# An attention kernel on one core: value products paired by step instead of two groups behind, and a reordered SP queue

## The chip, the core and the metric

The kernel runs on one core of a Trainium2 chip. The metric is the device time of one execution in microseconds. TensorE is called PE here, its weight loads PEld, VectorE DVE, ScalarE ACT, GpSimd POOL, and SyncE, which issues most transfers, SP.

## What is computed

One transformer layer over x of shape (2, 2048, 256) in float32: causal attention with 16 heads of 16 columns, of which each head has two softmaxes that are blended by a gate, then a layer norm, a gated feed-forward part with 768 hidden columns, and another layer norm.

```python
std_attn = softmax(where(mask, -inf, q @ k.T * scale))
std_out  = std_attn @ v
geo_attn = softmax(where(mask, -inf, (read_lines @ J_write.T) * inc_scale))   # 6 components each
geo_out  = geo_attn @ geo_v
combined = (1 - gate) * std_out + gate * geo_out
x = layernorm(x + combined @ out_w + out_b)
x = layernorm(x + (silu(x @ wg.T) * (x @ wu.T)) @ wd.T)
```

## The kernel before

There are three parts: projections (to about 278 us), attention (`attend`, to about 1419 us), and the feed-forward part with both norms (`finish`). Only `attend` is touched.

**Items.** `attend` works through 16 items, one for each of the 2 batches and 8 pairs of heads. One item covers 2048 queries in four query tiles of 512. Keys come in blocks of 128. `STEPS` lists, for each query tile `qt`, the work in steps. A step off the diagonal has two groups, each with one key block against 512 queries. At the diagonal there is one step of two groups (512 and 384 queries) and then, as the last step of the tile, one step with a single group (two key blocks, of 256 and 128 queries). This makes 20 steps and 36 groups an item. In this document the groups are numbered h = 0 to 35; the single-group steps are at h = 2, 9, 20 and 35, the last of each query tile (`LAST_OF`).

**One group.** For group h PE makes the transposed scores of both kinds for both heads into PSUM: G(h), the geometric ones (L1037), then D(h), the dot-product ones (L1043). ACT takes the exponential of each (L1218, `prob<-ex`); `ex` has two slots, so the scores of a unit can be written only when the exponential two units earlier is done (`ex_done`): G(h) needs the exponential of G(h-1), and D(h) that of D(h-1). POOL zeroes the masked triangle in diagonal groups (L1005). Then PE multiplies by the values: PV(h), L1132, which accumulates into the one PSUM bank `pv` over a query tile. `prob` has 8 slots, so ACT's units of group h also wait for PV(h-4) (`pv_done`).

**Lag.** PE's program for group h is: G(h); the dot-product maxima tiles of a later part (`max_tiles_of`, `mx`, L1075); D(h); then PV(h-2), always two groups behind (`BEHIND = 2`); and then, at h = 30 and h = 9 (`TURN`), the turn: PE transposes the row maxima (L1109) that DVE has just finished (`negm`, L1277).

**After the turn.** DVE copies the transposed maxima to `mrow` (L1296). SP writes them as extra rows into the query operands (`rows`, L895), where the scores of a later part read them: the EARLY rows, turned at h = 30, are needed by G(0) of the next item (`m_in[EARLY]`), the LATE rows, turned at h = 9, by G(21).

**Taking a tile.** After the last PV of a query tile, DVE copies `pv` to `on` (`take`, L1304). PE may begin the next tile's PV only after it (`on_ready`). DVE's program has the take of a tile two groups behind its last group: at h = 4, 11, 22, and 1 of the next item.

**SP's queue.** SP's program is in order, and waits in it hold what follows. For item `it` it is: store of the last tile of item it-1; loads 0 to 5 of the operands of item it+2; store of tile 0; LATE rows; store of tile 1; loads 6 to 17; the values of item it+2; store of tile 2; EARLY rows for item it+1; loads 18 to 23. Loads 0 to 11 are dot-product operands of 128 KB each, 12 to 23 geometric ones of 48 KB each; a store is 256 KB, the values are 1024 KB, the EARLY rows are 4 transfers of 6 KB. The stores' own waits are on `on_ready`, those of `rows` on `mrow_ready`.

Of the kernel before, what the change touches and what calls it, by code (L numbers as in the profile page):

```python
# [49 lines left out]
ITEMS = B * PAIRS_OF_HEADS  # L50
NKB = T // P
NQT = T // CH
# [13 lines left out]
NSET = 3  # L66
# [14 lines left out]
STEPS = steps()  # L81
NSTEP = len(STEPS)
# [4 lines left out]
PV_AT = {x: n for n, x in enumerate(PVS)}  # L87
# [5 lines left out]
FIRST_OF = {qt: min(s for s, x in enumerate(STEPS) if x[0] == qt) for qt in range(NQT)}  # L93
LAST_OF = {qt: max(s for s, x in enumerate(STEPS) if x[0] == qt) for qt in range(NQT)}
NPROB = 8
BEHIND = 2


def width(s, j):
# [712 lines left out]
def attend(nc, parts, values, raw, gates, ident, mask_qk, gate_z, wide, out_w, out_b, wg, wu, wd, weights,  # L812
           sets, fixed, rden, x, late):
    with ExitStack() as ctx:
# [56 lines left out]
        @block.sync  # L871
        def _(q):
            def load_v(it, to):
                q.dma_start(to["v"][:, :, :], values[it]).then_inc(to["v_in"], 16)

            def store(it, qt):

                q.wait_ge(on_ready, it * NQT + qt + 1)
                q.sem_inc(passed, 1)
                b, g = it // PAIRS_OF_HEADS, it % PAIRS_OF_HEADS  # L880
                q.dma_start(raw[b, :, bass.ds(g * (2 * VW), 2 * VW), qt * CH:(qt + 1) * CH],
                            on[qt % 2][:, :]).then_inc(on_st[qt % 2], 16)

            def rows(it, part, to):

                q.wait_ge(mrow_ready[part], it + 1)
                q.sem_inc(passed, 1)
                n, first = PART_BLOCKS[part], PART_FIRST[part] * P
                cols = slice(first, first + n * P)
                for a in range(2):  # L890
                    geo = to["geo"][0][HALF * a + GEO_ROWS:HALF * a + GEO_FULL, cols]
                    dot = to["dot"][0][HALF * a + DOT_MINOR:HALF * a + DOT_MINOR + 2, 1, cols]
                    for kind, dst in ((GEO, geo), (DOT, dot)):
                        at = (2 * kind + a) * 2 * n
                        q.dma_start(dst.rearrange("p (k t) -> p k t", t=P),  # L895
                                    mrow[part][at:at + 2 * n, :])\
                         .then_inc(m_in[part], 16)

            def item(it):
                far, more = sets[(it + 2) % NSET], it + 2 < ITEMS  # L900

                def load(which):
                    if more:
                        load_operands(q, parts, it + 2, far, which)

                if it:
                    store(it - 1, NQT - 1)
                    if it == PAIRS_OF_HEADS + 1:
                        store_den(q, rden, 0, late)
                    if more:  # L910

                        q.wait_ge(ex_ready, it * NEX)
                load(range(0, 6))
                store(it, 0)
                rows(it, LATE, sets[it % NSET])
                store(it, 1)
                load(range(6, 12))
                if it == 0:

                    q.wait_ge(gts_ready, 1)  # L920
                    q.dma_start(gates[:, :].rearrange("i (n t) -> (i n) t", t=P), gts[:, :]).then_inc(gts_st, 16)
                if it == PAIRS_OF_HEADS:

                    q.wait_ge(gts_st, 16)
                    for i in range(2):
                        q.wait_ge(on_st[i], it * NQT // 2 * 16)
                    load_den(q, raw, gates, 0, late)
                load(range(12, 18))
                if more:
                    if it:  # L930

                        q.wait_ge(pv_done, it * NPV)
                    load_v(it + 2, far)
                if it == ITEMS - 2:

                    q.wait_ge(late["rd_st"], 16)
                    load_att(q, raw, rden, 0, 0, late)
                    load_x(q, x, 0, 0, late)

                    q.wait_ge(pv_done, it * NPV)  # L940
                    load_att(q, raw, rden, 1, 1, late)
                    load_x(q, x, 1, 1, late)
                store(it, 2)
                if it + 1 < ITEMS:
                    rows(it + 1, EARLY, sets[(it + 1) % NSET])
                load(range(18, 24))
                if it == ITEMS - 1:

                    q.wait_ge(late["mix_ready"], 1)
                    load_att(q, raw, rden, 2, 0, late)  # L950

            load_operands(q, parts, 1, sets[1])
            q.dma_start(sets[1]["v"][:, :, :], values[1]).then_inc(sets[1]["v_in"], 16)
            rows(0, EARLY, sets[0])

            q.wait_ge(fixed, NSET * FIXES)
            for it in range(ITEMS):
                item(it)
            store(ITEMS - 1, NQT - 1)
# [61 lines left out]
        def _(pe):  # L1021
# [117 lines left out]
            def step(at, before, nxt, s, head):  # L1139

                it, which, use = at
                groups = len(STEPS[s][1])

                def earlier(h):
                    if h >= BEHIND:
                        times_v(*at, *PVS[h - BEHIND], head)
                    elif before is not None:
                        times_v(*before, *PVS[h - BEHIND], head)

                for j in range(groups):  # L1150
                    h = PV_AT[s, j]
                    to = at if h < LEAD else nxt
                    scores(it, which, s, j, GEO, head)
                    if to and MAX_IN[h]:
                        max_tiles_of(it, to, h)
                    scores(it, which, s, j, DOT, head)
                    if not nxt and (s, j) in PRODUCT_AT:
                        tt = PRODUCT_AT.index((s, j))

                        pe.wait_ge(late["mix_ready"], 1)  # L1160
                        if tt >= MX_RING:
                            pe.wait_ge(late["sums_ready"], tt - MX_RING + 1)
                        first_product(pe, tt, mx[:, tt % MX_RING, 0:D], late["mix"][0], weights["out"], late)
                    earlier(h)
                    if to and h in TURN:
                        turn(it, to, TURN.index(h))

            def item(at, before, nxt, head):

# [8 lines left out]
            def static(it):  # L1178
                return it, it % NSET, it // NSET
# [17 lines left out]
            pe.wait_ge(fixed, NSET * FIXES)  # L1197
            for it in range(1, ITEMS):
                item(static(it), static(it - 1), static(it + 1) if it < LAST_ITEM else None, False)
            for h in range(NPV - BEHIND, NPV):  # L1200
                times_v(*static(LAST_ITEM), *PVS[h], False)

        @block.scalar
        def _(act):
# [23 lines left out]
        def _(v):  # L1228
# [77 lines left out]
            def item(it, head, nxt):  # L1306
                for s in range(NSTEP):
                    for j in range(len(STEPS[s][1])):
                        h = PV_AT[s, j]
                        if h < LEAD or nxt:  # L1310
                            if MAX_IN[h]:
                                max_tiles_of(it, h)
                            if h in TURN:
                                turn(it, TURN.index(h))
                        if h == PV_AT[LAST_OF[NQT - 1], 0] + BEHIND - NPV and not head:
                            take(it - 1, NQT - 1, False)
                        for qt in range(NQT - 1):
                            if h == PV_AT[LAST_OF[qt], 0] + BEHIND:
                                take(it, qt, head)
                    if s == DEN_STEP and isinstance(it, int) and it == PAIRS_OF_HEADS:  # L1320
                        inverse(v, 0, late)
                    if not nxt:
                        if s == WEIGH_STEP:
                            v.wait_ge(late["att_in"][0], 8 * 16)
                            v.tensor_tensor(out=late["att"][0][:, :, :, :], in0=late["att"][0][:, :, :, :],
                                            in1=late["rr"][0][:, :, :, :], op=ALU.mult).then_inc(early_part, 1)
                        if s == WEIGH_STEP + 1:
                            v.wait_ge(early_part, 1)
                            mixed(v, 0, late)
                        for tt in range(TT):  # L1330
                            if s == PRODUCT_AT[tt][0] + 1:
                                first_sum(v, 0, 0, tt, mx[:, tt % MX_RING, 0:D], late)
                        if s == PRODUCT_AT[-1][0] + 1:
                            v.wait_ge(late["sums_ready"], TT)
                            moments(v, 0, 0, late["sums"], late, v_passed)
                            v.wait_ge(late["part_ready"], 1)
                            mixed(v, 1, late)
# [360 lines left out]
```

## Time and profile before

| what | value |
|---|---|
| median of 3 runs | 1735.6 us (1734.03 to 1736.76) |
| profiled execution | 1734.03 us, span 1732.3 us, mean granted PE clock 0.966 |
| PE busy | 1604.8 us, 93% of the span |
| ACT busy | 1223.8 us, 71% |
| DVE busy | 1073.9 us, 62% |
| POOL busy | 336.5 us, 19% |
| attention stage, 278.0 to 1418.8 us | PE 1122.8 us, ACT 1055.3 us busy in 1140.8 us |

The profiled execution took 1.7 us more than its span, and 1.6 us less than the median. Busy time of PE is that of pipelined matmuls with modelled ends: a matmul row runs from its first start to the end of its last output, and the next one may start before that. So starts, not ends, say how PE's program goes.

### The profile page before, as it was taken

Reading aid. Unit: us, or ns where it says so; the run is one execution under the profiler, and the core shown is the slowest. Engines: PE = TensorE matmul, PEld = TensorE weight load, DVE = VectorE, ACT = ScalarE, POOL = GpSimd, SP = SyncE. Lnnn points to the kernel's source line nnn. Section 1 sums busy time; section 2 is a strip of 40 time slices with the busy share of each in tenths; the row PEclk is TensorE's granted clock in tenths of the full one; section 3 lists DMA queues with packets and bytes.
Section 4 is the critical chain, followed back from the end, with each engine's and each line's share of the span. In section 5 each row is a group of like instructions: output and inputs, shape, how many; then the busy total and the mean of one; then the engine's idle time right before and its main releaser. Section 6 shows DMA issues by size and latency. Waiting matters only on the chain. (4 is left out here: it accounts for less than half of the span.)

```text
span 1732.3 us, 31799 instructions
## 1 busy us (share of the span) xinstructions
PE 1604.8 (93%) x11809; PEld 561.6 (32%) x11809; DVE 1073.9 (62%) x2621; ACT 1223.8 (71%) x1457; POOL 336.5 (19%) x479
## 2 busy tenths in 40 slices
PE   7988456999999999999999999999999989999997
PEld 4544211222222222222222222222222225555564
DVE  4776475676676776667667676677676424544333
ACT  3554314998999999999998999999999952221211
POOL 4333131122121211211202112021121232211000
PEclk9999756999999999999999999999999999999999
DMA  5665521212212122121121211212213024222000
GB/s 166 210 204 185 176 90 66 90 48 85 89 52 73 49 69 73 50 71 61 59 83 51 71 66 55 72 49 69 73 43 128 20 73 132 81 73 85 12 12 25
DMA packets 95580, 140.31 MB, mean 81 GB/s; under 512 B 6353, under 2 KB 64529, under 8 KB 93361
## 3 DMA queue, kind: packets, MB, share of 16 engines
q1 hardware_dynamic: 94208, 135.08, 23.5%
q0 software_dynamic: 624, 2.75, 0.6%
q8 instruction: 97, 1.59, 0.4%
q14 instruction: 75, 0.61, 0.1%
q10 hardware_dynamic: 576, 0.28, 0.1%
HBM read 81.96 MB, written 55.61 MB: 79 GB/s over the span
## 5 line engine op out<-in xcount | busy, mean ns | idle before, releaser
L1218 ACT ACTIVATE prob<-ex 128x1024 f32<-128x1024 f32 (+1 forms) x1152 | 1055.3, 975 | 128.6 <-PE ex L1037 111.7
L1237 DVE TENSOR_REDUCE mp<-mx 128x1 f32<-128x512 f32 x768 | 492.8, 685 | 203.5 <-PE mx L1075 203.5
L1132 PE MATMUL pv<-prob,va 128*32 128x512 f32 (+3 forms) x5120 | 588.6, 541 | 1.8 <-POOL prob L1005 0.4
L1005 POOL TENSOR_SCALAR_AFFINE_SELECT prob<-prob 128x256 f32<-128x256 f32 (+1 forms) x384 | 186.2, 485 | 966.7 <-ACT prob L1218 962.0
L1043 PE MATMUL ex<-dq,dk 34*128 34x512 bf16 (+7 forms) x2560 | 335.8, 348 | 7.9 <-ACT prob L1218 2.2
L1234 DVE CUSTOM_DVE_ANT_0 dull<-mx,mask_qk 128x128 f32<-128x128 f32 (+3 forms) x512 | 223.2, 487 | 97.0 <-PE mx L1075 96.9
L1075 PE MATMUL mx<-dk,dq 64*128 64x512 bf16 (+3 forms) x1280 | 227.4, 356 | 19.8 <-issue 12.4
L1037 PE MATMUL ex<-gq,gk 38*128 38x512 bf16 (+3 forms) x1280 | 218.8, 355 | 10.8 <-DMA dq<-mrow 9.1
L1037 PEld LDWEIGHTS ex<-gq,gk 38*128 38x128 bf16 x1280 | 56.5, 93 | 418.9 <-ACT prob L1218 363.9
L1132 PEld LDWEIGHTS pv<-prob,va 128*32 128x32 f32 x5120 | 108.5, 108 | 232.8 <-issue 187.2
L1561 ACT ACTIVATE sg<-pg 128x512 f32<-128x512 f32 x48 | 28.7, 597 | 219.1 <-PE pg L1501 219.0
L1043 PEld LDWEIGHTS ex<-dq,dk 64*128 64x128 bf16 (+1 forms) x2560 | 93.6, 94 | 165.3 <-ACT prob L1218 132.5
L575 POOL TENSOR_TENSOR sp<-d,sp 128x512 bf16<-128x512 f32 (+1 forms) x48 | 68.5, 1442 | 139.8 <-ACT sp L670 139.8
L1501 PE MATMUL pg<-y_t,wg_f 128*128 128x512 f32 x192 | 90.4, 593 | 1.1 <-ACT y_t L1544 1.1
L1517 PE MATMUL po<-wd_f,ht 128*128 128x256 f32 x384 | 85.0, 381 | 5.7 <-DVE ht L1629 5.7
L1501 PE MATMUL pg<-y_t,wu_f 128*128 128x512 f32 x192 | 90.2, 592 | 0.0
L594 PE MATMUL pn<-wv,xc 128*128 128x512 f32 x128 | 64.4, 627 | 23.5 <-DVE vn L746 15.6
L1629 DVE SCALAR_TENSOR_TENSOR ht<-pg,sg 128x512 f32<-128x512 f32 x48 | 33.1, 690 | 81.7 <-ACT sg L1561 81.7
L1075 PEld LDWEIGHTS mx<-dk,dq 64*128 64x128 bf16 x1280 | 64.8, 96 | 55.2 <-issue 19.1
L1517 PEld LDWEIGHTS po<-wd_f,ht 128*128 128x128 f32 x384 | 72.3, 190 | 17.6 <-issue 5.1
L613 PE MATMUL pr<-xc,wqk 128*128 128x512 f32 x128 | 62.1, 641 | 14.9 <-ACT sp L664 14.9
L1304 DVE COPY on<-pv 128x512 f32<-128x512 f32 x64 | 44.2, 690 | 39.6 <-PE pv L1132 37.6
(109 smaller groups left out, 902.2 us busy)
## 6 DMA issues: line engine op xcount, KB each, us to landing
values<-vn SPq DMA_DIRECT2D x32, 512.0 KB, 5.2
va<-values SPq DMA_DIRECT2D x16, 1024.0 KB, 18.0
raw<-on SPq DMA_DIRECT2D x64, 256.0 KB
parts_dot<-sp SPq DMA_DIRECT2D x32, 384.0 KB, 5.0
dq<-parts_dot SPq DMA_DIRECT2D x96, 128.0 KB
dk<-parts_dot SPq DMA_DIRECT2D x96, 128.0 KB
parts_geo<-sp SPq DMA_DIRECT2D x16, 288.0 KB, 2.9
gq<-parts_geo SPq DMA_DIRECT2D x96, 48.0 KB
```

The costliest lines, as they stand in the source:

```text
L575: g.tensor_tensor(out=sp3[m][0:n, SLOTS[m][2], :], in0=d32[m][0:n, :], in1=sp3[m][0:n, SLOTS[m][1], :], op=ALU.subtract).then_inc(p3_done, 1)
L594: pe.matmul(bank[:, 0, :], xc[par][:, k, tok], wv[:, k, :], start=k == 0, stop=k == NK - 1)
L1005: g.affine_select(out=cut, in_=cut, compare_op=ALU.is_ge, fill=0.0, base=0, pattern=[[0, nb], [1, P]], channel_multiplier=-1).then_inc(mas ...
L1037: last = pe.matmul(ex[:, n % 2, a * CH + at:a * CH + at + w], k_set[rows, keys], q_set[rows, queries], start=True, stop=True)
L1043: last = pe.matmul(ex[:, n % 2, a * CH + at:a * CH + at + w], k_set[rows, part, keys], q_set[rows, part, queries], start=part == 0, stop=p ...
L1075: last[a] = pe.matmul(mx[:, RING.bank[i], at:at + w], q_set[rows, 0, qb * P:(qb + 1) * P], k_set[rows, 0, k0:k0 + w], start=True, stop=True)
L1132: last = pe.matmul(pv[blk * VW:(blk + 1) * VW, CH - w:CH], sets[which]["v"][:, kb, blk * VW:(blk + 1) * VW], prob[UNIT_AT[s, j, kind] % NP ...
L1218: act.activation(prob[n % NPROB][:, :].rearrange("p (b c) -> p b c", b=2)[:, :, 0:w], ex[:, n % 2, :].rearrange("p (b c) -> p b c", b=2)[: ...
L1234: return v.tensor_tensor_reduce(out=scrap, in0=source, in1=mask_qk[:, CH - w:CH], scale=1.0, scalar=3 * MASKED, op0=ALU.add, op1=ALU.max, ...
L1237: return v.tensor_reduce(out=to, in_=source, axis=AX.X, op=ALU.max)
L1501: last = pe.matmul(pg[m % 2][:, i, :], w[:, k, m * P:(m + 1) * P], y_t[:, k, :], start=k == 0, stop=k == NK - 1)
L1517: last = pe.matmul(po[tt % 2][:, 0:D], ht[:, m, tt * P:(tt + 1) * P], wdf[:, m, :], start=m == 0, stop=m == NM - 1)
```

## The change

The value products are no longer two groups behind but paired by step: with group j of step s PE makes the PV of group j of step s-1. If step s has one group and step s-1 had two, both PVs of step s-1 come in it. So a single-group step (h = 2, 9, 20, 35) carries two PVs, the next group carries the PV of the single group, and the group after that carries none; elsewhere the lag is two groups as before. The turn is issued ahead of the PVs of its group and not behind them. DVE's takes move one group forward, to h = 3, 10, 21 and 0. In SP's queue loads 18 to 23 come ahead of the EARLY rows.

```diff
-BEHIND = 2
@@ SP, item(it)
                 store(it, 2)
+                load(range(18, 24))
+                if it == ITEMS - 1:
+                    q.wait_ge(late["mix_ready"], 1)
+                    load_att(q, raw, rden, 2, 0, late)
                 if it + 1 < ITEMS:
                     rows(it + 1, EARLY, sets[(it + 1) % NSET])
-                load(range(18, 24))
-                if it == ITEMS - 1:
-                    q.wait_ge(late["mix_ready"], 1)
-                    load_att(q, raw, rden, 2, 0, late)
@@ PE, step(at, before, nxt, s, head)
-                def earlier(h):
-                    if h >= BEHIND:
-                        times_v(*at, *PVS[h - BEHIND], head)
-                    elif before is not None:
-                        times_v(*before, *PVS[h - BEHIND], head)
+                def earlier(j):
+                    prev, ps = (at, s - 1) if s else (before, NSTEP - 1)
+                    if prev is not None and j < len(STEPS[ps][1]):
+                        times_v(*prev, ps, j, head)
                 for j in range(groups):
                     ...
                     scores(it, which, s, j, DOT, head)
+                    if to and h in TURN:
+                        turn(it, to, TURN.index(h))
                     ...
-                    earlier(h)
-                    if to and h in TURN:
-                        turn(it, to, TURN.index(h))
+                    earlier(j)
+                for j in range(groups, 2):
+                    earlier(j)
@@ PE, behind the last item
-            for h in range(NPV - BEHIND, NPV):
-                times_v(*static(LAST_ITEM), *PVS[h], False)
+            times_v(*static(LAST_ITEM), NSTEP - 1, 0, False)
@@ DVE, item(it, head, nxt)
-                        if h == PV_AT[LAST_OF[NQT - 1], 0] + BEHIND - NPV and not head:
-                            take(it - 1, NQT - 1, False)
-                        for qt in range(NQT - 1):
-                            if h == PV_AT[LAST_OF[qt], 0] + BEHIND:
-                                take(it, qt, head)
+                        if j == 0:
+                            if s == 0 and not head:
+                                take(it - 1, NQT - 1, False)
+                            for qt in range(NQT):
+                                if s - 1 == LAST_OF[qt]:
+                                    take(it, qt, head)
```

## Rows read from the trace of the kernel before

**Rows 1.** Windows, attention stage (busy us of each engine, then clock and DMA).
```profile
278.00:1418.80 1140.80, 1122.84 (x10228) 285.48 (x10229) 764.20 (x1941) 1055.31 (x1153) 203.28 (x395) 0.99 0.20 66
```

**Rows 2.** Timeline of ACT, item 6; bracket: idle before, and what ended it.
```profile
704.83 3.35 ACT L1218 ACTIVATE prob<-ex 128x1024 f32<-128x1024 f32 x4 [0.36 <-PE ex L1037]
...
710.45 11.21 ACT L1218 ACTIVATE prob<-ex 128x1024 f32<-128x1024 f32 x12 [0.51 <-PE ex L1037]
...
723.93 5.85 ACT L1218 ACTIVATE prob<-ex 128x1024 f32<-128x1024 f32 x6 [0.41 <-PE ex L1037]
730.01 13.34 ACT L1218 ACTIVATE prob<-ex 128x1024 f32<-128x1024 f32 x14 [0.24 <-PE ex L1037]
...
745.58 19.62 ACT L1218 ACTIVATE prob<-ex 128x1024 f32<-128x1024 f32 x20 [0.36 <-PE ex L1037]
...
775.12 3.35 ACT L1218 ACTIVATE prob<-ex 128x1024 f32<-128x1024 f32 x4 [0.36 <-PE ex L1037]
```

**Rows 3.** Timeline of PE around h = 20 of that item.
```profile
744.15 1.06 PE L1132 MATMUL pv<-prob,va 128*32 128x512 f32 x8
745.15 0.39 PE L1037 MATMUL ex<-gq,gk 38*128 38x512 bf16 x2
...
746.12 0.85 PE L1132 MATMUL pv<-prob,va 128*32 128x384 f32 x8
746.90 0.39 PE L1037 MATMUL ex<-gq,gk 38*128 38x512 bf16 x2
...
747.57 0.61 PE L1043 MATMUL ex<-dq,dk 64*128 64x512 bf16 x4
...
750.94 0.39 PE L1037 MATMUL ex<-gq,gk 38*128 38x512 bf16 x2
```

**Rows 4.** Windows; last two columns: DMA share of 16 engines, and GB/s.
```profile
709.30:710.00 0.70, 0.70 (x8) 0.00 (x0) 0.70 (x2) 0.64 (x1) 0.60 (x1) 1.00 0.11 23
827.00:834.00 7.00, 6.95 (x62) 1.57 (x58) 5.09 (x24) 6.83 (x8) 0.00 (x0) 1.00 0.14 51
849.95:850.85 0.90, 0.90 (x10) 0.06 (x5) 0.90 (x2) 0.77 (x2) 0.64 (x1) 1.00 0.02 9
918.50:924.00 5.50, 5.44 (x51) 1.90 (x51) 3.66 (x6) 2.99 (x4) 1.23 (x3) 0.69 0.07 25
994.80:995.60 0.80, 0.80 (x10) 0.05 (x4) 0.80 (x2) 0.68 (x1) 0.64 (x1) 1.00 0.05 10
1063.80:1065.90 2.10, 2.02 (x32) 0.80 (x26) 1.95 (x4) 1.73 (x3) 1.13 (x3) 1.00 0.00 0
```

**Rows 5.** Timeline of PE around the turn at h = 9.
```profile
722.24 1.06 PE L1132 MATMUL pv<-prob,va 128*32 128x512 f32 x8
723.24 0.33 PE L1109 MATMUL mx<-ident,negm 128*128 128x128 f32 x1
```

**Rows 6.** Timeline of DVE, the last row of maxima before that turn.
```profile
722.52 0.16 DVE L1277 TENSOR_TENSOR negm<-top,high 128x8 f32<-128x8 f32 x1
```

**Rows 7.** Timeline of POOL, masks of the single group h = 20.
```profile
744.68 1.34 POOL L1005 TENSOR_SCALAR_AFFINE_SELECT prob<-prob 128x512 f32<-128x512 f32 x2 [0.75 <-ACT prob L1218]
```

**Rows 8.** Timeline of SP: EARLY rows, loads 18 to 20, the last tile's store.
```profile
836.02 0.66 SPq L895 DMA_DIRECT2D gq<-mrow  x1
...
838.71 2.04 SPq L291 DMA_DIRECT2D gq<-parts_geo  x3
...
849.74 0.54 SPq L881 DMA_DIRECT2D raw<-on  x1
```

**Rows 9.** DMA packets between 488.0 and 492.1 us, and between 492.1 and 493.0 us.
```profile
DMA packets 104, 0.22 MB, mean 53 GB/s; under 512 B 0, under 2 KB 0, under 8 KB 103
...
DMA packets 109, 0.03 MB, mean 39 GB/s; under 512 B 106, under 2 KB 106, under 8 KB 109
```

**Rows 10.** Timeline of PE, G(0) of items 2 and 3.
```profile
422.94 0.39 PE L1037 MATMUL ex<-gq,gk 38*128 38x512 bf16 x2 [1.37 <-issue]
...
493.50 0.39 PE L1037 MATMUL ex<-gq,gk 38*128 38x512 bf16 x2 [0.20 <-issue]
```

More of the change, by code:

```diff
@@ L943, in item @@
                 store(it, 2)
-                if it + 1 < ITEMS:
-                    rows(it + 1, EARLY, sets[(it + 1) % NSET])
                 load(range(18, 24))
@@ L950, in item @@
                     load_att(q, raw, rden, 2, 0, late)
+                if it + 1 < ITEMS:
+                    rows(it + 1, EARLY, sets[(it + 1) % NSET])
             load_operands(q, parts, 1, sets[1])
```

## Prediction

> **What bounds the kernel now.** I read the windows by stage first: in attention PE is busy for 1122.8 of 1140.8 us and ACT for 1055.3 [rows 1]. That looks as if only PE counted. But the changed code alters the order of PE's work and not its amount, so the question is who waits for whom, and for that I went to ACT's timeline. An item repeats every 70.29 us (704.83 to 775.12 [rows 2]); the reader should look at the brackets. ACT runs for long stretches without a gap, 20 exponentials in 19.62 us or 0.981 us each, and its gaps, some 3.3 us an item, lie behind the single-group steps, at the turns, and where a tile was taken late: 0.36, 0.51, 0.41, 0.24, 0.36 us. PE's starts say the same from the other side. A full group takes G, maxima and D (0.97 us, from 745.15 to 746.12) and a PV (1.00 us, from 744.15 to 745.15), 1.97 us against ACT's 1.96 [rows 2, 3]. The two are tied within 1%; a lost 0.1 us on either is a loss of the item.
>
> The third resource is not on the page's busy table. In a plain stretch the DMA share is 0.14 of 16 engines at 51 GB/s [rows 4]: some two engines, which carry nearly all operand loads and stores. They are idle only for moments: windows without traffic to speak of stand at 709.3 to 710.0, 849.95 to 850.85, 994.8 to 995.6 and 1063.8 to 1065.9 us [rows 4]. From 710.0 to 849.95 two items' transfers run without a pause, 70.0 us each; from 995.6 to 1063.8 one item's take 68.2 us. So one item's transfers, W, are 68.2 to 70.0 us in a period of 70.3.
>
> **The change, part by part.**
>
> *Two PVs in the single-group step.* At h = 20, PV(19), 384 queries wide, moves ahead of G(21). It costs 0.78 us (746.12 to 746.90 [rows 3]). Before, G(21) started at 745.15 and ACT, already idle for 0.36 us, took it 0.43 us later, at 745.58 [rows 2, 3]. Now in steps: G(21) starts at 745.93, its exponential at 746.36. D(21) is done at 746.90, PV(20) takes 0.78, G(22) starts at 747.68. D(22) needs the exponential of D(21), which ends two units after 746.36, at 748.32; D(22) takes 0.53, and there is no PV behind it. G(23) needs the exponential of G(22), to 749.30; D(23) that of D(22), to 750.28. D(23) and PV(21) then take 0.53 and 1.00, so G(24) starts at 751.81, against 750.94 before [rows 3], and its exponential at 752.25, six units after 746.36, against 751.47 (six units after 745.58). The price of the crossing is 0.78 us. What would have hidden it is a stock of scores in front of ACT, and the 0.36 us gap says that there is none. The PE time saved two groups later is no gain: PE spends it waiting for exponentials, since `ex` holds only two units. Below this price there would have to be a stock; above it PE would have to lose more than PV(19) takes, so the bounds are 0.4 (the gap absorbed again further on) and 1.0 (a full PV).
>
> *The same at h = 35 and h = 2.* These lie two groups apart and share one recovery. By the same steps PV(34) and PV(1), 0.78 each, are 1.57; the early takes give back some 0.04 here. I take 1.53.
>
> *h = 9, with the turn.* PV(8) costs 0.78. The turn comes ahead of PV(7): D(9) is done at 722.24, `negm` is written at 722.68, and the transpose ran at 723.24, hidden behind PV(7) [rows 5, 6]. Without this cover PE waits from 722.24 until some 0.1 us behind 722.68, 0.53 us. Queued behind it are PV(7), PV(8) and G(10), for which ACT waits. DVE's copy to `mrow` comes earlier, so G(10)'s maxima tile no longer waits (it held back D(10) by some 0.1), and the take one group earlier removes the 0.24 us gap at 730.01 [rows 2], but not for ACT as a whole. I take 1.20.
>
> *The turn at h = 30* has no double PV. There the wait would be only some 0.19 us, an estimate: the maxima of h = 29 are made one group before, as those of h = 8 are, but D(30) is full (0.53 us) and so covers more than the narrower D(9). Both turns stand in bounds from 0 (maxima ready) to 1.00 (the whole PV that covered them).
>
> *Masks.* In the new order PV(20) comes right behind D(21). The two masks of h = 20 run from 744.68 to 746.02 [rows 7], and PV(20) would start at 746.90. Nothing is waited for; with a delay of a whole mask, 0.67, it still would be nothing.
>
> PE's own loop is then 1.53 + 1.20 + 0.78 + 0.19 = 3.70 us an item longer, 74.0 us.
>
> *SP's order.* Before, the EARLY rows were issued from 836.0 and loads 18 to 20 behind them from 838.7 [rows 8]. Issue is not landing. For item 3 no small packet moved up to 492.1 us, only the store ahead of the rows, and 106 in the 0.9 us behind it [rows 9]; G(0) of item 3 followed at 493.50, at least 0.5 us behind them, after 0.20 us of idle, and G(0) of item 2 had been held up by 1.37 us [rows 10]. So the rows queue behind everything issued ahead of them on the two engines, and have already come too late at times. Now loads 18 to 23, 288 KB, at 51 GB/s 5.6 us, stand ahead of them. The Trainium skill, "DMA: Bandwidth & Descriptors", section "Queues, rings and completion order", says that each DMA engine consumes its descriptors in ring order; by that the rows land 5.6 us later in the ring, and if instead they could pass the loads this part would cost nothing and the sum would be PE's alone.
>
> What follows is a second loop. The store of the last tile restarts the ring of each item. It is issued right after the take, which is now at h = 0: G(0), maxima and D(0) 0.97, PV(35) 0.78, the take some 0.85 with its wait, the issue 0.1. First data came 1.1 us after the issue (849.74 [rows 8] to 850.85 [rows 4]). Then W, whose last piece is now the EARLY rows, and 0.5 to the next G(0): 4.3 + W, 72.5 to 74.3 us. Before, the loop closed 5.6 us of loads earlier. The early take gives some 2 us of that back. PE's loop of 74.0 and this one tie; the longer decides. With W of 70 I add 0.3 to some items, 2 us in all.
>
> *The sum.* Item 0 has no crossing before it: 0.8 + 1.2 + 0.78 + 0.19 = 3.0. Items 1 to 14: 14 x 3.70 = 51.8. The last item makes no maxima from h = 10 on and has room on PE: 2.8. The late rows: 2. Against that the late rows of items 2 and 3 in the profiled execution, 1.37 + 0.20 [rows 10], are absorbed. 3.0 + 51.8 + 2.8 + 2 - 1.6 = 58 us. The profiled execution becomes 1734.0 + 58 = 1792; the median of the runs shown is 1.6 us above it, so 1793.6, and I say 1793. The feed-forward part starts later by the same and is not changed.
>
> **Rivals.**
>
> - *Row transfers decide.* If the ring doesn't restart earlier with the take (2 us), or W grows with new collisions, the second loop is up to 1.9 + 74.3 = 76.2 us, 2.2 more than PE's, on 14 items 31 us: 1824. For it: the ring is full and the rows have been late. Against it: PE's longer period gives the ring 3.7 us of air.
> - *The clock falls.* PE gets two more waits near each crossing. Once in the steady part the granted clock fell from full (2.4 GHz) towards half (1.2 GHz), to a mean of 0.69 over the 5.5 us from 918.5, which is 0.31 x 5.5 = 1.7 us of PE work [rows 4]. Once an item that is 15 x 1.7 = 26 us more: 1819. Against it: the new waits are 0.4 to 0.6 us each.
> - *ACT's stock hides half.* If the crossings cost 0.4: some 35 us, 1770.
> - *Faster.* The takes no longer stand between two PVs. If PE's stalls for them and for `mrow` are the real cause of the gaps and the moved PVs are covered, 0.15 + 0.24 + 0.1 = 0.5 us an item comes back: 1735.6 - 8 = 1728. It decides only if ACT holds 0.78 us of stock at the group behind a single-group step; it holds none [rows 2].
> - *No change.* By busy time PE has 18 us of idle in the whole stage [rows 1], and reordering adds no work, so a PE that is truly full could neither lose nor gain: 1736. The Trainium skill ("Trainium Kernel Development and Optimization", "Best Practices") warns that matmul busy share misjudges this engine; the trace agrees, since ACT has gaps that PE's starts set. Also here belongs a change whose waits are all absorbed.
>
> **How the numbers follow.** Forecast 0.75; row transfers 0.12; clock 0.04; half hidden 0.04; faster 0.03; no change 0.02. The forecast's own range, from turns at nothing (-12) to turns and crossings at their upper bounds (+20), is 1781 to 1813, and it holds most. The range 1772 to 1814 adds the half-hidden case's near end and the milder part of the transfers' case. A measurement of this kernel tells some 0.2%, 3.5 us, from no change. Slower 0.95, same 0.02, faster 0.03.
>
> **What would show it.** In the changed profile an item's period of ACT should be about 74.0 us. ACT's gap before G(21) should be 1.1 us and not 0.36, that at h = 0 and h = 3 1.1 to 1.3, that at h = 10 about 1.7. PE should wait for exponentials ahead of G(23) and D(23), 0.4 to 0.5 each, wait about 0.5 for `negm` at h = 9, and never for a take. The small packets of the EARLY rows should land within 1 us of the next G(0). If G(0) is late by several us in each item, the transfers decide; if PE's granted clock dips in each item, the clock; if the gaps are unchanged, my crossing is wrong.

## The result and the profile after

The changed kernel takes 1794.2 us (median of 4 runs, 1790.9 to 1795.0) against 1735.3 us (4 runs, 1734.0 to 1736.8): a ratio of 1.0336, 95% interval 1.0318 to 1.0353, or 59 us more. The forecast was 1793. The profiled execution took 1791.5 us with a span of 1789.8, 57.5 us more than before; the total is met, but it is made of other parts than the forecast gave it.

The first view is that of the attention stage by windows, to be read beside [rows 1]: nearly the same busy time on every engine, in 57.2 us more. The second line is a stretch in which the clock fell, the third one item's transfers, the fourth the pause of the transfers behind them.

```profile
278.00:1476.00 1198.00, 1126.78 (x10227) 291.08 (x10223) 761.07 (x1941) 1048.51 (x1152) 203.14 (x395) 0.99 0.19 62
...
428.00:436.00 8.00, 6.75 (x54) 2.52 (x58) 4.53 (x7) 4.87 (x6) 1.97 (x5) 0.57 0.04 9
...
732.20:801.90 69.70, 66.60 (x604) 16.78 (x604) 45.70 (x121) 62.09 (x68) 10.40 (x21) 1.00 0.19 63
...
802.10:806.30 4.20, 3.28 (x38) 1.23 (x38) 2.96 (x5) 3.16 (x4) 1.17 (x3) 1.00 0.00 0
```

ACT's timeline over the same item as [rows 2] shows where the time is: the gap at h = 0 is 1.59 us (0.36 before), at h = 3 1.15 (0.51), at h = 10 1.54 (0.41), at h = 21 1.01 (0.36), and the next item begins with a gap of 2.49. The period is 803.14 - 728.77 = 74.37 us.

```profile
728.77 4.77 ACT L1217 ACTIVATE prob<-ex 128x1024 f32<-128x1024 f32 x6 [1.59 <-PE ex L1036]
734.69 5.61 ACT L1217 ACTIVATE prob<-ex 128x1024 f32<-128x1024 f32 x6 [1.15 <-PE ex L1036]
...
749.31 5.61 ACT L1217 ACTIVATE prob<-ex 128x1024 f32<-128x1024 f32 x6 [1.54 <-PE ex L1036]
755.10 13.34 ACT L1217 ACTIVATE prob<-ex 128x1024 f32<-128x1024 f32 x14 [0.19 <-PE ex L1036]
...
771.31 5.60 ACT L1217 ACTIVATE prob<-ex 128x1024 f32<-128x1024 f32 x6 [1.01 <-PE ex L1036]
777.11 13.82 ACT L1217 ACTIVATE prob<-ex 128x1024 f32<-128x1024 f32 x14 [0.19 <-PE ex L1036]
...
803.14 3.35 ACT L1217 ACTIVATE prob<-ex 128x1024 f32<-128x1024 f32 x4 [2.49 <-PE ex L1036]
```

PE's timeline around h = 9 and h = 20 of that item answers to [rows 3, 5]. The two PVs of a single-group step stand as one row of 16 matmuls; PE waits 0.42 us for `negm` ahead of the turn at h = 9, and 0.31 us each for exponentials ahead of G(23) and D(23). The last row is G(0) of the next item, held up by its EARLY rows.

```profile
746.98 0.33 PE L1108 MATMUL mx<-ident,negm 128*128 128x128 f32 x1 [0.42 <-DVE negm L1276]
747.23 1.71 PE L1131 MATMUL pv<-prob,va 128*32 128x512 f32 x16
748.88 0.39 PE L1036 MATMUL ex<-gq,gk 38*128 38x512 bf16 x2
...
769.24 1.71 PE L1131 MATMUL pv<-prob,va 128*32 128x512 f32 x16
770.88 0.39 PE L1036 MATMUL ex<-gq,gk 38*128 38x512 bf16 x2
...
774.22 0.39 PE L1036 MATMUL ex<-gq,gk 38*128 38x512 bf16 x2 [0.31 <-ACT prob L1217]
...
775.14 0.61 PE L1042 MATMUL ex<-dq,dk 64*128 64x512 bf16 x4 [0.31 <-ACT prob L1217]
...
802.71 0.39 PE L1036 MATMUL ex<-gq,gk 38*128 38x512 bf16 x2 [1.42 <-issue]
```

The packets of the transfers from 798.0 to 800.3 us and from 800.3 to 802.1 us answer to [rows 9]. SP had issued the EARLY rows by 794.63 us (the fence after this one), yet up to 800.3 us 27 packets of the loads ahead of them still moved and only 4 small ones. Of the 113 behind, 107 are small and 6 are the last of the loads, which now come one at a time where they had come in pairs: one of the two engines is already at the rows. G(0) followed at 802.71.

```profile
DMA packets 31, 0.11 MB, mean 48 GB/s; under 512 B 4, under 2 KB 4, under 8 KB 31
...
DMA packets 113, 0.05 MB, mean 27 GB/s; under 512 B 107, under 2 KB 107, under 8 KB 113
```

SP's timeline: the first and the last EARLY rows, and the store of the last tile, which is issued 2.7 us behind G(0) and starts the transfers of the next item. Compare [rows 8].

```profile
790.66 0.66 SPq L894 DMA_DIRECT2D gq<-mrow  x1
...
792.72 1.91 SPq L894 DMA_DIRECT2D dq<-mrow  x1
...
805.39 0.51 SPq L880 DMA_DIRECT2D raw<-on  x1
```

ACT's gap ahead of G(0) is, for items 1 to 15, 1.01, 4.83, 3.71, 1.01, 2.07, 1.59, 2.49, 2.21, 3.26, 3.02, 2.24, 1.97, 2.40, 2.21 and 1.00 us. What the crossing alone leaves is 1.0 (experiment 2), so the rows are late for 12 of these 15 items. The periods of items 1 to 14, from one G(0) to the next in ACT's timeline, run from 72.89 to 77.35 us and add up to 1043.4; the shortest is the last, behind whose start no operands remain to be loaded ahead of the rows. Before, the same fourteen added up to 990.2.

### The profile page after: what moved, and what is told of

Its sections match the earlier page's. It is cut to its first block and busy times, and to the rows that moved or that the text cites. A ratio compares the mean times of both kernels' runs of the same rounds, so it can differ in the third digit from the quotient of the medians.

```text
span 1789.8 us, 31799 instructions
## 1 busy us (share of the span) xinstructions
PE 1609.8 (90%) x11809; PEld 567.9 (32%) x11809; DVE 1073.1 (60%) x2621; ACT 1217.1 (68%) x1457; POOL 337.2 (19%) x479
## 3 DMA queue, kind: packets, MB, share of 16 engines
q8 instruction: 97, 1.59, 0.4%
## 5 line engine op out<-in xcount | busy, mean ns | idle before, releaser
L1131 PE MATMUL pv<-prob,va 128*32 128x512 f32 (+3 forms) x5120 | 576.5, 541 | 0.4 <-POOL prob L1004 0.4
L1131 PEld LDWEIGHTS pv<-prob,va 128*32 128x32 f32 x5120 | 114.3, 108 | 240.2 <-issue 217.5
```

The source lines that it names most:

```text
L1131: last = pe.matmul(pv[blk * VW:(blk + 1) * VW, CH - w:CH], sets[which]["v"][:, kb, blk * VW:(blk + 1) * VW], prob[UNIT_AT[s, j, kind] % NP ...
```

## The experiments

The first four separate the two halves of the change, PE's order and SP's order; the next four the single steps; the last three follow a loss that the experiments themselves brought up.

**1. The SP order alone.** The kernel before, with loads 18 to 23 ahead of the EARLY rows.

```diff
                 store(it, 2)
-                if it + 1 < ITEMS:
-                    rows(it + 1, EARLY, sets[(it + 1) % NSET])
                 load(range(18, 24))
                 ...
+                if it + 1 < ITEMS:
+                    rows(it + 1, EARLY, sets[(it + 1) % NSET])
```

> The kernel before with loads 18 to 23 ahead of the EARLY rows and nothing else of the change. Ring theory: the rows wait behind one item's transfers (69.5 us in the changed trace) on two DMA engines, and the next round begins only with the store of the last tile, which here is still at h = 1, so the loop is 5.7 us from G(0) to its first data, plus 69.5, plus 0.5 to the next G(0): 75.7 us an item against 70.3, 14 items, some 5 more for the items in which POOL also loads weights: 1735 + 80 = 1815 us, slower than the whole change, with G(0) late by over 5 us in each item. Rival, the rows are hidden or do not queue behind the loads: 1735 us.

Measured: 1830.6 us (ratio 1.0555, 1.0533 to 1.0576). The SP order alone costs 94.5 us, and is slower than the whole change. ACT's timeline, two G(0) of the middle:

```profile
744.74 1.02 ACT L1218 ACTIVATE prob<-ex 128x1024 f32<-128x1024 f32 x1 [5.98 <-PE ex L1037]
...
822.29 1.02 ACT L1218 ACTIVATE prob<-ex 128x1024 f32<-128x1024 f32 x1 [6.57 <-PE ex L1037]
```

The period is 77.55 us. The store of the last tile restarts the transfers 7.4 to 9.0 us behind the rows here (6.3 once), against mostly 4.4 to 4.6 us in the changed kernel, because its take comes a group later. The windows around the two late G(0) show a further part, the clock:

```profile
743.60:751.00 7.40, 6.78 (x64) 2.20 (x66) 4.34 (x7) 5.07 (x6) 2.26 (x5) 0.77 0.01 2
...
819.00:826.00 7.00, 4.35 (x24) 1.16 (x24) 1.42 (x3) 2.60 (x3) 0.81 (x2) 0.51 0.03 9
```

At the first G(0) the granted clock is 0.77 over 7.4 us, at the second 0.51 over 7.0 us, near half (1.2 GHz). Over the execution it is 0.945 on average, 0.966 before. The periods of items 1 to 14 exceed 14 x 70.30 by 97.2 us; 74.9 of these are longer gaps ahead of G(0), and the other 22.3 lie between the gaps, where the clock is low. The expected 1815 us had nothing for this and was 15.6 too low; how much of the 94.5 us the clock causes was not separated.

**2. PE's order alone.** The changed kernel with SP's queue as before (the same lines as in experiment 1, put back).

> The changed kernel with SP's order as before, so only PE's order and DVE's takes are new. Theory as predicted (PE's loop is 74.0 us an item, the transfers only tie): 1790 us, nothing comes back. Theory from the changed trace (PE's own loop is 72.9 us, as in the one item without late rows, and the transfers decide the rest): 1735 + 14 x 2.6 + 1.8 + 3.5 - 1.7 = 1775 us, an ACT gap of 1.0 us ahead of G(0) in every item.

Measured: 1772.8 us (1.0215, 1.0197 to 1.0232). So the pairing and the turn cost 1772.75 - 1736.11 = 36.6 us, and the SP order on top of them 1794.24 - 1772.75 = 21.5 us. The time is 2 us below the 1775 worked out from the changed kernel's trace, and 17 below the 1790 of the prediction's own terms. ACT's timeline, two G(0): a period of 72.89 us, and a gap of 1.00 in every item.

```profile
718.75 4.76 ACT L1217 ACTIVATE prob<-ex 128x1024 f32<-128x1024 f32 x6 [1.00 <-PE ex L1036]
...
791.64 4.77 ACT L1217 ACTIVATE prob<-ex 128x1024 f32<-128x1024 f32 x6 [1.00 <-PE ex L1036]
```

**3. The same with the turn behind the PVs.**

```diff
                     scores(it, which, s, j, DOT, head)
-                    if to and h in TURN:
-                        turn(it, to, TURN.index(h))
                     earlier(j)
+                    if groups == 2 and to and h in TURN:
+                        turn(it, to, TURN.index(h))
                 for j in range(groups, 2):
                     earlier(j)
+                if groups == 1 and to and h in TURN:
+                    turn(it, to, TURN.index(h))
```

> As e2, but the turn stays behind the PVs of its group, as in the kernel before. If the two waits for negm (0.42 us at h = 9, 0.15 at h = 30 in the changed trace) are lost in full: 0.57 x 16 = 9 us less than e2. If the wait at h = 9 is mostly given back because the copy to mrow comes earlier and G(10)'s maxima tile no longer waits: 2 to 4 us less than e2. Prediction's own terms (0.42 for the turn within 1.20, and 0.19): 10 us less.

Measured: 1767.8 us (1.0181, 1.0163 to 1.0199), 4.9 us under experiment 2; the period is 72.49 us. PE's timeline shows the turn covered again: no bracket at `negm`.

```profile
735.66 1.71 PE L1131 MATMUL pv<-prob,va 128*32 128x512 f32 x16
737.30 0.33 PE L1108 MATMUL mx<-ident,negm 128*128 128x128 f32 x1
737.56 0.39 PE L1036 MATMUL ex<-gq,gk 38*128 38x512 bf16 x2
```

**4. The changed kernel with its stores split.** Each store of a value tile (128 partitions, 256 KB) becomes two transfers of 64 partitions (the counts in the waits on stores double with it; the diff shows the store alone). This shortens the load of the ring (the transfers queued on SP's engines) without touching their order.

```diff
-                q.dma_start(raw[b, :, bass.ds(g * (2 * VW), 2 * VW), qt * CH:(qt + 1) * CH],
-                            on[qt % 2][:, :]).then_inc(on_st[qt % 2], 16)
+                for k in range(2):
+                    q.dma_start(raw[b, k, bass.ds(g * (2 * VW), 2 * VW), qt * CH:(qt + 1) * CH],
+                                on[qt % 2][k * HALF:(k + 1) * HALF, :]).then_inc(on_st[qt % 2], 16)
```

> The changed kernel with each store of a tile as two transfers, one of each kind's 64 partitions, instead of one whose slowest dimension is 2. Ring theory: the stores (4 x 5.4 us an item on two DMA engines) leave the two busy engines, the item's transfers fall to about 48 us there, the rows are never late although the loads are ahead of them, and the time is that of e2, about 1775 us. Rival, the rows are late because of SP's issue or of the order itself and not of the two engines' load: 1794 us, or more with four more issues an item.

Measured: 1777.3 us (1.0243, 1.0225 to 1.0261), 17 us less than the changed kernel. All late rows are gone; a period is 72.9 us, here from one G(0) to the next:

```profile
718.00 4.77 ACT L1218 ACTIVATE prob<-ex 128x1024 f32<-128x1024 f32 x6 [1.01 <-PE ex L1037]
...
790.88 4.76 ACT L1218 ACTIVATE prob<-ex 128x1024 f32<-128x1024 f32 x6 [1.01 <-PE ex L1037]
```

With the loads still ahead of the rows, this shows that the SP order costs only through the length of the transfers' loop. It left 4.6 us more than experiment 2, although the items are as long; experiments 9 to 11 are about these.

**5. The turn alone.** The kernel before with the turn ahead of its PV, lag of two groups and SP's order unchanged.

> The kernel before with only the turn moved ahead of the PV of its group. As the prediction sized it, 0.42 to 0.53 us at h = 9 and 0.19 at h = 30, all of it lost: 0.6 to 0.7 us an item, 1736 + 11 = 1747 us. From the pair e2 and e3 (0.40 us an item, 5 us in all): 1736 + 6 = 1742 us. If PE's wait before the exponentials at h = 11 and 30 takes it up: 1736 us.

Measured: 1739.5 us (1.0017, 1.0008 to 1.0026) against 1735.9 for the kernel before, 3.6 us slower: more than the nothing and less than the 6 us that were expected as alternatives, and far from the 11 of the prediction's own sizes. PE's timeline and then ACT's: the wait for `negm` is 0.42 us, and the gap ahead of G(10)'s exponential grows from 0.41 [rows 2] to 0.90.

```profile
723.53 0.33 PE L1109 MATMUL mx<-ident,negm 128*128 128x128 f32 x1 [0.42 <-DVE negm L1277]
723.79 1.06 PE L1132 MATMUL pv<-prob,va 128*32 128x512 f32 x8
```

```profile
725.22 19.13 ACT L1218 ACTIVATE prob<-ex 128x1024 f32<-128x1024 f32 x20 [0.90 <-PE ex L1037]
```

An item takes 70.64 us, 0.34 more than 70.30. Behind the turn the 0.24 us gap is gone, which gives part of the wait back. The takes are where they were, so this gap belonged to the turn and not, as the prediction had it, to the late take.

**6 and 7. The stores split in the kernel before.** Experiment 6 is the kernel before with split stores; experiment 7 has the loads ahead of the EARLY rows as well.

> The kernel before with each store as two transfers of 64 partitions. Ring theory: the rows of items 2 and 3 are no longer late (1.7 us in the trace before) and nothing else changes: 1734 us, 2 below before, at the edge of what can be told. Rival, wider stores collide with the values' load or hold SP: 1736 us or more.

> Kernel e1 (loads ahead of the EARLY rows, PE as before) with split stores. Ring theory: with the stores off the two busy engines the item's transfers there are about 48 us of 70, the order of loads and rows no longer matters, no G(0) is late and the granted clock stays at full: 1734 to 1736 us, the whole 95 us of e1 gone. Rival, SP's order itself is what costs: above 1800 us.

Measured: 1737.5 us (1.0010, 1.0001 to 1.0019) and 1737.2 us (1.0006, 0.9997 to 1.0015). The SP order that cost 94.5 us in experiment 1 costs nothing once the stores are split. ACT's timeline of experiment 7: 70.28 us, gaps of 0.36 us at G(0) of each item.

```profile
702.49 3.35 ACT L1219 ACTIVATE prob<-ex 128x1024 f32<-128x1024 f32 x4 [0.36 <-PE ex L1038]
...
772.77 3.35 ACT L1219 ACTIVATE prob<-ex 128x1024 f32<-128x1024 f32 x4 [0.36 <-PE ex L1038]
```

The late rows of the kernel before, 1.7 us, were gone too, and yet neither kernel was faster than it. That missed what experiment 6 was to bring; experiments 9 to 11 say why.

**8. One crossing alone.** The kernel before, where only h = 20 carries two PVs, h = 21 the next and h = 22 none, with the take at h = 21 (the diff shows PE's side).

```diff
                 def earlier(h):
-                    if h >= BEHIND:
+                    if h in (L20, L20 + 1, L20 + 2):
+                        for g in ((L20 - 2, L20 - 1), (L20,), ())[h - L20]:
+                            times_v(*at, *PVS[g], head)
+                    elif h >= BEHIND:
```

> The kernel before with one crossing alone in the new order: PV(18) and PV(19) at h = 20, PV(20) at h = 21, none at h = 22, the take at h = 21; nothing else. As predicted, 0.78 us an item: 1736 + 12.5 = 1748.5 us, and G(21) 0.78 us later. From the changed trace (two PVs back to back take 1.64 us and not 1.00 + 0.78): 0.64 us an item, 1736 + 10 = 1746 us, ACT's gap ahead of G(21) 1.01 us, and the maxima, masks and everything else as before. If the early take gives something back: below 1746.

Measured: 1746.2 us (1.0053, 1.0039 to 1.0067); the period is 70.95, so one crossing costs 0.65 us. PE's timeline, then ACT's: two PVs back to back take 749.93 - 748.29 = 1.64 us and not 1.00 + 0.78, and ACT's gap is 1.00 us, 0.64 more than 0.36.

```profile
748.29 1.71 PE L1133 MATMUL pv<-prob,va 128*32 128x512 f32 x16
749.93 0.39 PE L1038 MATMUL ex<-gq,gk 38*128 38x512 bf16 x2
```

```profile
750.36 5.61 ACT L1222 ACTIVATE prob<-ex 128x1024 f32<-128x1024 f32 x6 [1.00 <-PE ex L1038]
```

**9 to 11. All stores split but the very last.** In the profiles of experiments 4, 6 and 7 attention is as short as hoped, and ACT has a gap of 8.18 to 8.59 us behind it, where 2.84 is usual (in experiment 7, the row of ACT's timeline below).

```profile
1451.73 0.60 ACT L1562 ACTIVATE sg<-pg 128x512 f32<-128x512 f32 x1 [8.59 <-PE pg L1502]
```

The delay begins at the last store. SP's timeline shows it, first in the kernel before, then in experiment 7. The load of `den` waits for the store ahead of it: 8.45 us after a whole store, 2.98 after a split one.

```profile
1417.21 0.54 SPq L881 DMA_DIRECT2D raw<-on  x1
1425.66 0.55 SPq L296 DMA_DIRECT2D den<-raw  x1
```

```profile
1414.38 1.14 SPq L882 DMA_DIRECT2D raw<-on  x2
1417.36 0.57 SPq L296 DMA_DIRECT2D den<-raw  x1
```

So the chunk loads land sooner, and POOL starts its large operations sooner. POOL's and then DVE's timeline of experiment 7 show them in the same time: the four normalisations on DVE take 7.60 us. Two of them alone last 2.44 and 4.58 us, about as long as POOL's two operations.

```profile
1438.57 2.41 POOL L338 TENSOR_TENSOR xin<-xin,ob 128x1024 f32<-128x1024 f32 x1 [17.25 <-DMA xin<-in_x]
1440.95 4.54 POOL L353 TENSOR_TENSOR va<-va,dq 128x2048 f32<-128x2048 f32 x1
```

```profile
1438.04 7.60 DVE L1620 TENSOR_SCALAR y<-sums,mean_var,rstd 128x256 f32<-128x256 f32 x4
```

In the kernel before they took 1.38 us, with POOL starting only behind them, as these two fences of POOL and of DVE show.

```profile
1444.92 2.35 POOL L338 TENSOR_TENSOR xin<-xin,ob 128x1024 f32<-128x1024 f32 x1 [21.27 <-DMA xin<-in_x]
```

```profile
1441.41 1.38 DVE L1619 TENSOR_SCALAR y<-sums,mean_var,rstd 128x256 f32<-128x256 f32 x4
```

The three kernels keep the last store whole: experiment 9 from experiment 6, 10 from 7, 11 from 4.

```diff
+                if it == ITEMS - 1 and qt == NQT - 1:
+                    q.dma_start(raw[b, :, bass.ds(g * (2 * VW), 2 * VW), qt * CH:(qt + 1) * CH],
+                                on[qt % 2][:, :]).then_inc(on_st[qt % 2], 16)
+                    return
                 for k in range(2):
```

> The kernel before with every store of a value tile as two transfers of 64 partitions, except the very last one (tile 3 of item 15), which stays a single transfer as before. Theory: in the run with all stores split, attention was faster but the part behind it lost 5.5 us: the last store was through in 3.0 us rather than 8.4, the loads behind it landed sooner, POOL's large additions and products for the next chunks then began 5 to 6 us earlier and fell on DVE's four normalisations (7.60 us rather than 1.38), and PE waited 3.8 us for DVE. With the last store whole, the four normalisations take about 1.4 us again and ACT has no gap of 8 us; the time is 1737.5 - 5.5 = 1732 us, some 0.2% under the kernel before. Rival (the split itself slows what comes behind, or DVE and POOL meet anyway because of where the chunk loads fall): the gap of 8 us stays, and the time is 1737.

> The same, and in the SP queue loads 18 to 23 ahead of the EARLY rows. Theory: attention as with all stores split and loads first (last exponential ends at about 1411.8 us), the part behind it 317.7 us as in the kernel before rather than 323.1; profiled span about 1729.5, median 1731 to 1732 us, faster than the kernel before by 0.2%. Rival: no gain behind attention, 1737.

> The changed kernel with every store but the very last as two transfers. With all stores split it ran in 1777.3 us, 4.6 more than the pairing alone with the old SP order (1772.75), although its items are as long. Theory: those 4.6 us are the same meeting of POOL and DVE behind attention (a gap of ACT of 8.18 us where 2.84 is usual), so with the last store whole it is 1777.3 - 5 = 1772.5 us, the same as the pairing alone. Rival: the loads ahead of the EARLY rows cost the 4.6 us in a way the item periods don't show, and it stays at 1777.

Measured: 1733.6 us (0.9991, 0.9982 to 1.0000), 1733.2 us (0.9983, 0.9974 to 0.9992) and 1773.4 us (1.0217, 1.0203 to 1.0231), each 3.9 us under its partner of before. The kernel before itself ran 0.6 to 0.8 us faster beside them (1735.3 us, for 1735.9 beside experiments 6 and 7 and 1736.1 beside 4), so 3.1 to 3.3 us are the store's. In experiment 10 DVE's timeline has the short normalisations again:

```profile
1436.35 1.38 DVE L1624 TENSOR_SCALAR y<-sums,mean_var,rstd 128x256 f32<-128x256 f32 x4
```

Experiment 11 is within 0.7 us of experiment 2, so nothing else of that size was hidden in experiment 4's 4.6 us. Experiment 10 is 2 us faster than the kernel before, the only version here whose interval lies below 1. Experiments 9 and 10 missed the expected 1732 and 1731 to 1732 by some 1.5. In the profile of experiment 10 a wait of ACT one round further on is 22.69 us, where the kernel before has 18.70. What sets that one was not tried.

## Why the prediction was right, and where it was not

The total was right, 1793 for 1794.2, and so were the direction and the first mechanism: each single-group step delays the group behind it, ACT has no stock to hide that, and the empty slot later gives nothing back. That the total came within 1.2 us is luck: two of its terms were wrong by 15 to 21 us each, with opposite signs, and what was given back was underrated by 4.

| term of the sum, us | predicted | measured | from |
|---|---|---|---|
| item 0 | 3.0 | 1.7 | periods of ACT, 74.66 - 72.92 |
| items 1 to 14, PE's own loop | 51.8 | 36.4 | 14 x (72.90 - 70.30), experiment 2 |
| late rows, items 1 to 14 | 2 | 22.8 | periods of after, 1043.4 - 14 x 72.90 |
| stalls of before, given back | -1.6 | -6.0 | periods of before, 990.2 - 14 x 70.30 |
| last item | 2.8 | 3.5 | ACT, first to last exponential, 76.26 - 72.78 |
| sum | 58 | 58.4 | |

The profiled execution grew by 57.5; the difference lies ahead of attention (0.3 us) and behind it (0.6). The term of item 0 is loose, since this period ran from 71.9 to 73.0 us in the profiles of four kernels with the old order of PE (the kernel before and experiments 6, 7 and 10). The upper end of the forecast's range, +20, holds only the turns at their bound; with the crossings at 1.0 us, as its words say, it would be some +34.

**The crossing.** Predicted 0.78 us at h = 20, measured 0.65 (experiment 8). The step that failed is that PV(19) costs what it cost between two groups of scores. PE's starts in the changed kernel give 770.88 - 769.24 = 1.64 us for both, 0.14 less than 1.78 [rows 3]. A pair of neighbouring PVs saves one passage from PV to scores. The rest held: the gap before G(21) is 1.01 us for the 1.1 predicted, and PE waits for exponentials ahead of G(23) and D(23), if 0.31 rather than 0.4 to 0.5.

**The pair h = 35 and 2.** Predicted 1.53, measured 0.94. This is not from a run of its own: it is what 2.60 an item leaves when the turns and the other crossings are taken off. ACT's rows agree. From the exponential of G(0) to that of G(3) it is 734.69 - 728.77 = 5.92 us, against 710.45 - 704.83 = 5.62 before, so the second crossing adds 0.30 and leaves some 0.64 for the first. Twice 0.65 would be 1.30, and here the premise "ACT and PE are tied" failed as well. The prediction took ACT's pace as 0.981 us an exponential, from 20 of them in 19.62 us [rows 2]. That row joins exponentials across idles too short to be shown as a gap; it gives PE's pace. Behind a gap six exponentials take 5.60 us (after, 771.31), and a single one 1.02 (experiment 1, 744.74), so in free run one follows another after (5.60 - 1.02) / 5 = 0.92 us: 1.83 a group against PE's 1.97. ACT thus catches up by 0.14 us a group behind a gap, and of two delays that lie two groups apart the second falls partly into the recovery of the first. That the recovery is the cause is argued from these rows; no run has the pair alone.

**h = 9 and the turns.** Predicted 1.20 at h = 9, and 0.86 by a split (0.65 of crossing, and a wait for `negm` of 0.42 of which about half comes back); predicted 0.19 at h = 30, and 0.15 by the same split. Together the turns cost 0.34 us an item in experiment 5 (3.6 us in all) and 0.40 in experiments 2 and 3 (4.9 us), for the 0.6 predicted (1.20 - 0.78 + 0.19). The wait itself, 0.42 for 0.53, was nearly right, and so was the reason to expect something back.

**The masks** cost nothing, as predicted: ahead of PV(20) PE has no wait.

**The transfers' loop.** Its size was right: 4.3 + W = 72.5 to 74.3 us was predicted, and the trace gives pauses of mostly 4.4 to 4.6 us (802.1 to 806.3 without traffic, above) and, for items 3 to 12, W of 68.0 to 71.1 (69.7 in the window above), with most periods of items 3 to 13 between 73.9 and 74.4. The step that failed is the comparison: it stood against a loop of PE of 74.0, which is 72.9. So the rows decide in nearly every item, by 1.6 us on average (22.8 / 14), and not in some by 0.3. The ring behaves as the prediction's rival *row transfers decide* says, at its milder price. The Trainium skill, "DMA: Bandwidth & Descriptors", section "Queues, rings and completion order", has each engine take its descriptors in ring order; the trace agrees: up to 800.3 us, 5.7 us after the last row was issued, the loads issued ahead still moved, and 107 of 111 small packets came after that.

The four kernels of experiments 1 and 2 read crosswise say the same: the SP order costs 94.5 us with the old order of PE and 21.5 with the new. Over items 1 to 14 the changed kernel's periods add up to 1043.4 us, experiment 1's to 1081.4; so the transfers' loop itself is 38 us shorter, as the early take restarts it 3 to 4 us sooner and the clock stays up. The other 36 are PE's own loop, 2.60 us an item longer, in which the transfers can hide.

**Items 1 and 2**, at whose ends the gaps are 4.83 and 3.71 us, have a W of 72.0 and 71.4 us; POOL's queue loads feed-forward weights in that time. This the forecast did not have. There the clock falls to 0.57 over 8 us (428.0 to 436.0, above) and to 0.66 over 5 us (506.0 to 511.0). The periods of items 2 and 3 are together 3.1 us longer than 72.90 plus the lateness of the next rows; these 3.1 are part of the 22.8 in the table. So the rival *the clock falls* occurred, but only in these two places and as a consequence of late rows; behind the gap of 2.49 us it stayed at 1.00 (802.1 to 806.3), and so it did at the gap of 3.26 us (951.0 to 957.0).

**The give-back.** Of the 6.0 us by which the kernel before's items exceed 70.30, 3.6 are in item 9, and not from rows. DVE's timeline and then PE's, of the kernel before, show PE waiting 1.95 us for maxima that stand behind the inversion of `den` on DVE. The fall of the clock in [rows 4] at 918.5 us comes behind that wait. Experiment 2 still loses 1.8 there. The changed kernel doesn't: its item 9 takes 74.90 us, which is 72.90 and the 2.0 by which the next rows are late.

```profile
913.83 3.34 DVE L307 RECIPROCAL den<-den 128x512 f32<-128x512 f32 x1
```

```profile
918.56 0.39 PE L1075 MATMUL mx<-dk,dq 64*128 64x512 bf16 x1 [1.95 <-DVE mp L1237]
```

*ACT's stock hides half* occurred at one crossing of four: the second of the pair costs 0.30, the others some 0.65. *Faster* and *no change* did not occur. In the kernel before PE had waited for a take only once, for 0.2 us, so the earlier takes had next to nothing to give back on PE.

## What to carry to other kernels

A lag between producer and consumer that is uniform in groups keeps the work between two hand-overs equal; pairing by step puts two pieces in one slot, and an engine behind it without stock pays nearly the whole piece, while the empty slot later gives nothing back. Only a second delay close behind the first was cheaper here. Before small transfers that something waits for are moved behind large ones, add up the loop of the queue (last piece, restart, all transfers) and set it beside the loop of the engine; a per cent or two decide. A row that joins many instructions gives the pace at which they came, and not the pace at which that engine can work: for the latter look at neighbouring starts behind a gap.

## What the runs showed of the hardware

- A store of 256 KB from all 128 partitions, whose slowest dimension is 2, let the load that waited for it go 8.45 us after its issue; as two transfers of 64 partitions, 2.98 us. Splitting all stores made the SP order free (94.5 us against none).
- Large element-wise work on POOL held up DVE: four operations that take 1.38 us together took 7.60 us while POOL worked for 2.41 + 4.54 us. The Trainium skill, "SBUF — State Buffer", section "Who interferes with whom", tells of a port pair that DVE and GpSimd hold exclusively for a whole instruction; the trace agrees, as two of DVE's four lasted 2.44 and 4.58 us and the last ended 0.15 us behind POOL's second. Transfers that landed sooner thus cost some 3 to 4 us.
- At two ACT gaps of some 6 us (5.98 and 6.57) the granted clock was 0.77 over 7.4 us and 0.51 over 7.0 us; at the wait of PE for the rows of 1.42 us it was full (1.00 over 4.2 us).
- Two PVs in a row took 1.64 us for 1.78 apart.
